# One step of a recurrent network beside an attention layer: first-stage terms in halves, head sums in another stage

**Profile.** The page is one execution under the profiler, slowest core; times in us unless marked ns, Lnnn a source line. Parts: engine busy times, 40 slices in busy tenths (PEclk is TensorE's granted clock), DMA queues, the critical chain, the costliest instruction groups (busy, mean ns, idle before and its releaser), DMA issues.

```text
span 497.8 us, 21888 instructions; the slowest of 8 cores (494.4 to 497.8 us)
## 1 busy us (share of the span) xinstructions
PE 447.9 (90%) x6496; PEld 339.5 (68%) x6496; DVE 428.4 (86%) x2537; ACT 275.6 (55%) x1239; POOL 323.5 (65%) x698
## 2 busy tenths in 40 slices
PE   0499999999999999999999999999999967699995
PEld 0498777766776677677767766776677645377774
DVE  2799999999999999999999999999999934799961
ACT  1456764565666566655665566566555432365651
POOL 1449884477877887877688678867885755023443
PEclk9999999555555555555555555555555569799999
DMA  7970000000020011001000200020002002514341
GB/s 160 335 271 3 3 4 4 23 5 3 4 66 3 3 25 46 2 4 45 24 3 4 55 15 3 3 68 2 5 3 67 3 2 66 165 66 149 113 164 65
DMA packets 10406, 25.56 MB, mean 51 GB/s; under 512 B 1712, under 2 KB 1712, under 8 KB 9904
## 3 DMA queue, kind: packets, MB, share of 16 engines
q1 hardware_dynamic: 9712, 23.60, 15.3%
q10 hardware_dynamic: 576, 0.56, 0.6%
HBM read 15.77 MB, written 8.39 MB: 49 GB/s over the span
## 4 chain that ended last, share of the span: by engine, by line
PE 44%; DVE 24%; issue 14%; POOL 8%; ACT 6%; DMA 2%; POOLq 1%; ACTq 0%; DVEq 0%
PE psum L537 17%; PE psum L525 12%; DVE tanh_delta L1071 5%; DVE stage_out L1029 5%; DVE psum L1048 5%; PE psum L643 5%; POOL pd_part L1338 3%; PE psum L600 3%; DMA bias_col<-bias_c 2%; PE psum L452 2%; ACT tanh_f L799 2%; POOL head_rms L1348 2%; ACT tanh_step L799 1%; PE psum L620 1%; DVE x_tile L1044 1%
## 5 line engine op out<-in xcount | busy, mean ns | idle before, releaser
L537 PE MATMUL psum<-tanh_delta,coup_hi 128*128 128x16 f16 x4096 | 151.6, 175 | 12.2 <-DVE tanh_delta L1071 5.3
L537 PEld LDWEIGHTS psum<-tanh_delta,coup_hi 128*128 128x128 f16 x4096 | 129.5, 105 | 25.4 <-DVE tanh_delta L1071 18.8
L799 ACT ACTIVATE tanh_f<-stage_out 128x32 f32<-128x32 f32 x384 | 71.8, 226 | 115.2 <-DVE stage_out L1029 114.7
L537 PEld LDWEIGHTS psum<-tanh_moved,coup_lo 128*128 128x128 f16 x1000 | 59.7, 123 | 74.5 <-issue 69.0
L1029 DVE TENSOR_TENSOR stage_out<-psum,known 128x32 f32<-128x32 f32 x512 | 82.7, 188 | 7.8 <-issue 1.3
L537 PE MATMUL psum<-tanh_moved,coup_lo 128*128 128x16 f16 x1000 | 75.2, 186 | 1.2 <-DVE stage_out L1029 0.7
L525 PE MATMUL psum<-wqkv_lo,xg_hi 128*128 128x512 f32 (+1 forms) x114 | 76.1, 697 | 0.0
L1338 POOL TENSOR_TENSOR pd_part<-p_part,drive 128x64 f32<-128x64 f32 x192 | 59.3, 323 | 23.6 <-ACT p_part L789 22.6
L525 PE MATMUL psum<-wqkv_hi,xg_lo 128*128 128x512 f32 (+1 forms) x125 | 73.8, 639 | 0.0
L525 PE MATMUL psum<-wqkv_hi,xg_hi 128*128 128x512 f32 (+1 forms) x132 | 73.0, 618 | 0.0
L1048 DVE SCALAR_TENSOR_TENSOR psum<-stage_out,psum 128x64 f32<-128x64 f32 x320 | 68.8, 222 | 1.6 <-issue 1.4
(11 more groups left out here) (147 smaller groups left out, 889.6 us busy)
## 6 DMA issues: line engine op xcount, KB each, us to landing
v_scratch<-v_row SPq DMA_DIRECT2D x16, 256.0 KB
x_all<-v_scratch SPq DMA_DIRECT2D x8, 512.0 KB, 4.2
wqkv_f<-w_qkv SPq DMA_DIRECT2D x1, 3072.0 KB, 26.0
x_all<-x_T SPq DMA_DIRECT2D x4, 512.0 KB, 25.7
wemb_f<-w_emb SPq DMA_DIRECT2D x1, 2048.0 KB, 16.6
x_scratch<-x_row SPq DMA_DIRECT2D x8, 256.0 KB
x_in<-x_scratch SPq DMA_DIRECT2D x8, 256.0 KB, 5.0
out<-wemb_f SPq DMA_DIRECT2D x8, 256.0 KB, 4.2
```

The costliest lines, as they stand in the source:

```text
L537: mm = pe.matmul(ps_chunk(chunk), w[:, k, chunk * P:(chunk + 1) * P], x[:, k, :], start=(anew and k == 0 and chunk % 2 == 0), stop=(k == C ...
L799: act.activation(tanh_of(n)[:, half], stage_in(n)[:, half], ACT.Tanh, scale=to_q[s]).then_inc(tanh_f32_ready, 1)
```

**Old kernel.**

- time, median of 3 runs (lowest to highest): 498.71 us (498.65 to 499.66)
- the profiled execution: its own time, its span on the slowest core: 499.45 us, 497.8 us
- spans of the 8 cores: 494.4 to 497.8 us
- granted TensorE clock by core (core 1, the profiled one, is the lowest): 0.814, 0.667, 0.986, 0.986, 0.984, 0.984, 0.986, 0.984
- busy share on the slowest core: PE, DVE, POOL, ACT: 90%, 86%, 65%, 55%
- `gather` (L1029), 512 operations of 32 columns: 82.7 us busy, 188 ns each
- adds to `base` and to the sum for p that read `stage_out` (L1048), 320 of 64 columns: 68.8 us busy, 222 ns each
- sums of `pd_part` on POOL (L1338), 192: 59.3 us busy, 323 ns each
- chain of waits, shares of the span: PE, DVE, issue, POOL, ACT: 44%, 24%, 14%, 8%, 6%

**Task.**

```python
def _derivative(q, p, drive, coupling, bias):
    i_couple = jnp.tanh(q) @ coupling.T                 # coupling 512 x 512
    dq = q - q ** 3 / 3.0 - p + drive + i_couple + bias
    dp = EPSILON * (q + ALPHA - BETA * p)
    return (dq, dp)
# one step: four derivatives, each at a q and p built from the last one; then
#   q, p = clip(q + DT/6 (dq1 + 2 dq2 + 2 dq3 + dq4)), the same for p
x = x + recurrence(cond, cond, x)                       # x: 128 rows x 64 steps x 512
# attention over the 64 steps of a row, 16 heads of 32:
xn = _rms_norm(x, g_norm) * (1.0 + scale) + shift       # scale, shift = cond @ W_emb + b_emb
q, k, v = xn @ W_qkv;  q, k = _rms_norm(q), _rms_norm(k)   # by head
o = softmax(q k^T / sqrt(32)) v
x = x + o + o @ W_out
```

**Change tried.**

`own0` and the `known` tile of the first stage are computed in two halves of 32 columns, and `gather` waits for its half alone. The `add_to_p` of the first stage goes to the start of the second. The head sums go from the second stage to the third (one slot later), and the second stage has one order in all steps. In the third stage the start of `base[3]` stands behind `find_own` where there are head sums; `add_to_p(t, 1)` is in this stage in all steps. In the fourth stage `add_to_p(t, 2)` stands ahead of the tanh differences and `add_to_p(t, 3)`, which makes `p_raw`, behind `find_own`, in all steps. The wide slots and two copies of the projections have other places.

```diff
@@ -308,6 +308,11 @@
 
             return tanh_f32[n % 2] if n % STAGES else tanh_step[n // STAGES % 2]
 
+        def known_count(n, h):
+
+            t, s = divmod(n, STAGES)
+            return (STAGES + 1) * t + (s + 2 if s else h + 1)
+
         def stage_in(n):
 
             return q_first if n == 0 else stage_out[(n - 1) % STAGES]
@@ -351,12 +356,12 @@
         XG_AT, HI_AT, LO_AT = [3, 4], [5, 9], [9, 13]
         TURN_AT, ROW_SQ_AT, MEAN_AT, ROW_AT, RMS_AT = [6, 7, 8, 9], 14, 17, 18, 18
 
-        QKV_AT, WIDE_AT, MOVED_FROM = 10, (10, 11, 16, 17, 18, 20, 21, 22), 2
+        QKV_AT, WIDE_AT, MOVED_FROM = 10, (10, 16, 20, 24, 26, 28, 30, 36), 2
         PRODUCTS = 3 * C
-        QK_COPY_AT, V_COPY_AT = [21, 22, 30, 31], [42, 43]
+        QK_COPY_AT, V_COPY_AT = [21, 22, 31, 32], [42, 43]
         QK_ADD_AT, V_ADD_AT = [22, 23, 33, 34], [46, 47]
 
-        HEAD_SQ_AT, HEAD_SUM_AT, HEAD_ROOT_AT, HEAD_NORM_AT = [23, 25, 34, 38], [25, 29, 37, 41], [26, 30, 38, 42], [28, 32, 40, 44]
+        HEAD_SQ_AT, HEAD_SUM_AT, HEAD_ROOT_AT, HEAD_NORM_AT = [23, 25, 34, 38], [26, 30, 38, 42], [26, 30, 38, 42], [28, 32, 40, 44]
         QT_AT, KT_AT, QT_COPY_AT, KT_COPY_AT = [31, 32, 33, 34], [44, 45, 46, 47], [35, 39], [49, 51]
         DRIVE_AT, LASTS = [26, 27, 27, 29], KT_COPY_AT[1] + 1
 
@@ -1027,7 +1032,7 @@
                 half = slice(h * HALF, (h + 1) * HALF)
                 dve.wait_ge(coupled, 2 * n + h + 1)
                 dve.tensor_tensor(stage_out[n % STAGES][:, half], ps_couple[h], known[n % 2][:, half],
-                                  ALU.add)._wait_ge(known_ready, n + 1).then_inc(input_ready, 1)
+                                  ALU.add)._wait_ge(known_ready, known_count(n, h)).then_inc(input_ready, 1)
 
             def clip_q(t):
 
@@ -1080,7 +1085,7 @@
 
                 dve.wait_ge(base_ready, n + 1)
                 dve.tensor_tensor(known[n % 2][:, :], base[:, n % STAGES, :], own[:, :],
-                                  ALU.subtract)._wait_ge(own_ready, n + 1).then_inc(known_ready, 1)
+                                  ALU.subtract)._wait_ge(own_ready, (STAGES - 1) * (n // STAGES) + n % STAGES).then_inc(known_ready, 1)
 
             def stage0(t):
 
@@ -1099,33 +1104,28 @@
                     split_coupling()
                 dve.wait_ge(q1_ready, t + 1)
                 add_to(base0[:, :], q1[:, :], GAIN[0][0], pd_part[:, 0, :])._wait_ge(pd_ready, STAGES * t + 1).then_inc(base_ready, 1)
-                stt(own0[:, :], q1_sq[:, :], SQ_LIMIT if t else 0.0, q1[:, :], ALU.min if t else ALU.add,
-                    ALU.mult)._wait_ge(sq_ready, n + 1).then_inc(own_ready, 1)
+                for h in range(2):
+                    half = slice(h * HALF, (h + 1) * HALF)
+                    stt(own0[:, half], q1_sq[:, half], SQ_LIMIT if t else 0.0, q1[:, half], ALU.min if t else ALU.add,
+                        ALU.mult)._wait_ge(sq_ready, n + 1).then_inc(own0_ready, 1)
+                dve.wait_ge(base_ready, n + 1)
+                for h in range(2):
+                    half = slice(h * HALF, (h + 1) * HALF)
+                    dve.tensor_tensor(known[n % 2][:, half], base0[:, half], own0[:, half],
+                                      ALU.subtract)._wait_ge(own0_ready, 2 * t + h + 1).then_inc(known_ready, 1)
+
+            def stage1(t):
+
+                n = STAGES * t + 1
                 add_to_p(t, 0)
-                dve.wait_ge(base_ready, n + 1)
-                dve.tensor_tensor(known[n % 2][:, :], base0[:, :], own0[:, :], ALU.subtract)._wait_ge(own_ready, n + 1).then_inc(known_ready, 1)
-
-            def stage1(t):
-
-                n = STAGES * t + 1
-                for tile, j in heads_at(n):
-                    sum_heads(tile, j)
-                if not heads_at(n):
-                    add_to(base[:, 1, :], q1[:, :], GAIN[1][0], pd_part[:, 1, :])._wait_ge(pd_ready, STAGES * t + 2).then_inc(base_ready, 1)
-                    add_to_p(t, 1)
+                add_to(base[:, 1, :], q1[:, :], GAIN[1][0], pd_part[:, 1, :])._wait_ge(pd_ready, STAGES * t + 2).then_inc(base_ready, 1)
                 background(n)
                 tanh_change(n, 0)
                 tanh_change(n, 1)
                 find_own(n)
-                if heads_at(n):
-                    add_to(base[:, 1, :], q1[:, :], GAIN[1][0], pd_part[:, 1, :])._wait_ge(pd_ready, STAGES * t + 2).then_inc(base_ready, 1)
-                else:
-                    start_base2(t)
+                start_base2(t)
                 find_known(n)
-                if heads_at(n):
-                    start_base2(t)
-                else:
-                    end_base2(t)
+                end_base2(t)
 
             def start_base2(t):
 
@@ -1139,33 +1139,42 @@
             def stage2(t):
 
                 n = STAGES * t + 2
-                heads = heads_at(n - 1)
-                if heads:
-                    end_base2(t)
-                add_to(base[:, 3, :], q1[:, :], GAIN[3][0], pd_part[:, 3, :])._wait_ge(pd_ready, STAGES * t + 4).then_inc(base3_step, 1)
-                if t and not heads:
-                    add_x1(t - 1)
-                background(n)
-                tanh_change(n, 0)
-                tanh_change(n, 1)
-                find_own(n)
-                add_to(base[:, 3, :], stage_out[0][:, :], GAIN[3][1], base[:, 3, :])._wait_ge(base3_step, 2 * t + 1).then_inc(base3_step, 1)
-                find_known(n)
-                add_to_p(t, 1 if heads else 2)
-
-            def stage3(t):
-
-                n = STAGES * t + 3
-                heads = heads_at(n - 2)
-                dve.wait_ge(input_ready, 2 * n)
-                add_to(base[:, 3, :], stage_out[1][:, :], GAIN[3][2], base[:, 3, :])._wait_ge(base3_step, 2 * t + 2).then_inc(base_ready, 1)
-                add_to_p(t, 2 if heads else 3)
+                heads = heads_at(n)
+                if not heads:
+                    start_base3(t)
+                    if t:
+                        add_x1(t - 1)
+                for tile, j in heads:
+                    sum_heads(tile, j)
                 background(n)
                 tanh_change(n, 0)
                 tanh_change(n, 1)
                 find_own(n)
                 if heads:
-                    add_to_p(t, 3)
+                    start_base3(t)
+                else:
+                    add_to_p(t, 1)
+                find_known(n)
+                add_to(base[:, 3, :], stage_out[0][:, :], GAIN[3][1], base[:, 3, :])._wait_ge(base3_step, 2 * t + 1).then_inc(base3_step, 1)
+                if heads:
+                    add_to_p(t, 1)
+
+            def start_base3(t):
+
+                add_to(base[:, 3, :], q1[:, :], GAIN[3][0], pd_part[:, 3, :])._wait_ge(pd_ready, STAGES * t + 4).then_inc(base3_step, 1)
+
+            def stage3(t):
+
+                n = STAGES * t + 3
+                heads = heads_at(n - 1)
+                dve.wait_ge(input_ready, 2 * n)
+                add_to(base[:, 3, :], stage_out[1][:, :], GAIN[3][2], base[:, 3, :])._wait_ge(base3_step, 2 * t + 2).then_inc(base_ready, 1)
+                add_to_p(t, 2)
+                background(n)
+                tanh_change(n, 0)
+                tanh_change(n, 1)
+                find_own(n)
+                add_to_p(t, 3)
                 find_known(n)
                 if heads and t:
                     add_x1(t - 1)
```

More of the change, by code:

```diff
@@ L268, in fhn_attention_program @@
             sem(n) for n in ("issued_summed", "moved_ready", "moved_used", "ident_16_ready"))
-        sq_ready, own_ready, base_ready, known_ready = (
-            sem(n) for n in ("sq_ready", "own_ready", "base_ready", "known_ready"))
+        sq_ready, own0_ready, own_ready, base_ready, known_ready = (
+            sem(n) for n in ("sq_ready", "own0_ready", "own_ready", "base_ready", "known_ready"))
         q1_ready, p_ready, p_part_ready, p_sum_first, p_sum_step = (
@@ L1101, in stage0 @@
                 add_to(base0[:, :], q1[:, :], GAIN[0][0], pd_part[:, 0, :])._wait_ge(pd_ready, STAGES * t + 1).then_inc(base_ready, 1)
-                stt(own0[:, :], q1_sq[:, :], SQ_LIMIT if t else 0.0, q1[:, :], ALU.min if t else ALU.add,
-                    ALU.mult)._wait_ge(sq_ready, n + 1).then_inc(own_ready, 1)
-                add_to_p(t, 0)
+                for h in range(2):
+                    half = slice(h * HALF, (h + 1) * HALF)
+                    stt(own0[:, half], q1_sq[:, half], SQ_LIMIT if t else 0.0, q1[:, half], ALU.min if t else ALU.add,
+                        ALU.mult)._wait_ge(sq_ready, n + 1).then_inc(own0_ready, 1)
                 dve.wait_ge(base_ready, n + 1)
-                dve.tensor_tensor(known[n % 2][:, :], base0[:, :], own0[:, :], ALU.subtract)._wait_ge(own_ready, n + 1).then_inc(known_ready, 1)
+                for h in range(2):
+                    half = slice(h * HALF, (h + 1) * HALF)
+                    dve.tensor_tensor(known[n % 2][:, half], base0[:, half], own0[:, half],
```

(8 more changed lines are left out.)

**Predicted.** The prediction took the ring of gather, tanh, difference and product to bound the kernel: 9.0 us gained in the first stage, half lost waiting for POOL, other terms zero, leaving 4.5 us; likeliest 494.2 us, range 488.5 to 501.0.

**Outcome.** Change in run time: +1.2%.

The changed kernel takes 504.69 us (504.10 to 505.29) beside 498.68 us, a ratio of 1.0117 (95% interval 1.0099 to 1.0136): slower by about 5.8 us. The profiled execution spans 503.1 us on its slowest core (500.3 to 503.1 over the cores). Nearly all of it lies in the 64 steps: from the first clip of q to the last it is 378.5 us on the profiled core, beside 373.2.

A forecast was written before the change was run, and what follows sets the result against it.

The forecast's parts named there:

- the first stage waits for `known` and not for the products: First stage: products end at 297.96, yet the gather starts at 298.15, right behind `known`, which runs until 298.12.
- taking the addition to the p sum out from ahead of `known` frees 0.14 us a step: First stage, on DVE: frees 0.14 us, under the 0.19 that PE would allow; 9.0 us over 64 steps.
- the ring: The repeating loop of gather, tanh, difference and product, which the prediction took to set the pace.
- the step that the prediction read: The step whose first stage showed products ending at 297.96, `known` at 298.12 and the gather starting at 298.15.
- I take that as even: First stage: the halves add two operations, but the first gather waits for one half only; counted as no net effect.
- half of the gain would survive the wait for POOL in the second stage: Second stage: `base[1]` waits for POOL; half of the steps taken as bound so, leaving 4.5 of 9.0 us.
- p, made later, would cost less than the gain: Steps without head sums: `p_raw` some 0.4 us later; its outweighing the gain thought less likely; slower overall given 0.22.
- these 505 us: Contrary case: 0.2 us of late p reaches the ring in 32 steps, first gain lost in all; about 505 us.
- everything that POOL makes of p comes later: On POOL, which idles 0.61 us for `p_raw`: its parts of p come later; 0.2 us assumed to reach the ring.
- the head sum costs nothing one stage later: Head sums moved from second to third stage: they fill the same gap one stage later, counted as zero.
- the wide slots cost nothing new: Moved wide slots of the projections: no new cost, counted as zero.

**Why the prediction was wrong.**

It forecast 494.2 us and a gain of 4.5; measured was 504.7 us and a loss of 5.8. The main cause of the loss is that p is made later: the change moves `p_raw`, the last link of the p sum, behind the tanh differences in the steps without head sums, and the parts that POOL makes of p then reach DVE too late. With `p_raw` put back early and all else of the change kept, the kernel took 499.96 us.

- **That the first stage waits for `known` and not for the products** was right. That taking the addition to the p sum out from ahead of `known` frees 0.14 us a step, 9.0 us in all, was not: with the first stage changed alone that stage became 0.07 us shorter, 4.3 us in 63 steps. The 0.14 us is the distance of two starts, what the addition takes of DVE; `known` reads `own0` and has to wait for its end besides. In the kernel before `known` starts 0.26 us after `own0` with the addition between (median), and in the later stages 0.26 us after `own` with nothing between and 0.27 us with one operation: the addition cost the ring next to nothing. It did only where it was late itself, because POOL had not yet made what it reads, in 20 of 63 steps; the step that the prediction read was one of these (0.35 us from `own0` to `known`). With the first stage changed alone the way from `base` to the gather became 0.13 us shorter in these 20 steps and 0.05 us in the others. Those 0.05 us are the halves', of which the prediction said "I take that as even": a half of `own0` takes 0.187 us in the record where the whole took 0.219, and the first half of `known` starts 0.22 us after it. The Trainium skill, in "Perfetto Trace Analysis", section "Optimizing Scalar/DVE Operations", says that breaking up instructions may let work finish sooner where ScalarE or VectorE is not saturated but causes bubbles on other engines, and that each operation has an overhead per instruction. The trace agrees with both: the gather came earlier, if by little, with DVE busy for 86% of the span, and the second half of `own0` starts 0.09 us after the first, where the operation behind the whole one started 0.13 us after it.

- **That half of the gain would survive the wait for POOL in the second stage** failed too. With the first stage changed alone the kernel measured 499.84 us beside 499.05 us, no gain at all, and POOL was the smaller reason: DVE's recorded waits for the parts of p rose from 1.7 to 3.1 us. The larger one is a term that the prediction put at nothing, the place where the addition goes instead: it and the ones pushed on by it stand at the ends of other stages, and these grew, the second from 1.55 to 1.70 us in steps with head sums, the third from 1.50 to 1.61 us in the others. In the change the additions stand in part elsewhere, so this split holds for the kernel with the first stage changed alone.

- **That p, made later, would cost less than the gain** is the step that turned the sign, and it is the main cause of the result. The prediction named the way, gave it 505 us, and set it aside because "steps with head sums have lived with that order already". Late p alone, in the steps without head sums, took the kernel before from 499.23 to 506.42 us; taken back out of the changed kernel, it left 499.96 us. Steps with head sums had not lived with it for nothing. The p that a step makes late is read in the step behind it, and of the nine waits of DVE for parts of p in the kernel before (t = 5, 16, 24, 32, 40, 43, 51, 56, 59) all but the first lie right behind a step with head sums. They lie in steps without head sums; where two steps with head sums follow each other there was none, and there the kernel before had `base[1]` behind `find_own`, where a late part holds up less. The change puts it ahead of the differences in all steps. That this order is the reason was not tried by itself. And the first 14 steps have no head sums at all; among them are those in which POOL splits the projection weights in every slot, and these (t = 3 to 8) took 6.2 to 6.9 us each instead of 5.7 to 6.4, half of the loss of all steps. That these 505 us lie so near the measured time is partly luck: the estimate counts 32 steps without head sums where there are 38, spreads the loss evenly, and leaves out the head sums.

- **How late p becomes time** was left open as "everything that POOL makes of p comes later". For the most part it is POOL's queue. In a step with background work (t = 5) `p_state` starts about 0.5 us later, then comes a background operation of 0.73 us, then the parts: over all steps DVE's waits for them went from 1.7 to 12.4 us. With the same late p but the parts ahead of the background these waits were gone and the kernel took 490.58 us. As that is below the kernel before as well, the new order gives more than late p had cost, and how much of the 14 us is late p's is not shown. The Trainium skill states in "PSUM — Partial Sum Buffer", section "Engine vs sequencer instructions", that the queues of ScalarE, VectorE and GpSimdE are strict first in, first out; the trace agrees: in step t = 5 of the changed kernel `pd_part` starts at 50.09, behind a `wqkv_lo` that began at 49.41 and is 0.73 us long, though what it needs of ACT was done at 49.42 (ACT's row, not shown).

- **That the head sum costs nothing one stage later** was wrong, by the smaller part. Moved alone, with the order of operations that goes with it, it made the kernel before 2.6 us slower. The third stage of steps with head sums grew from 1.33 to 1.50 us, as one addition more stands behind its tanh differences, but their second stage shrank by as much (4.0 us more and 3.9 less in all). What remains is the root on POOL, 1.67 us long, which begins later and holds up `p_state` and the first base of the next step: the first stages took 3.2 us more, of which the fourth gave 1.6 back.

- **That the wide slots cost nothing new** held: with them back in their old places the changed kernel took 505.64 us beside 504.69 us, no less.

What stays open: how the rest of the loss, about 0.2% with `p_raw` put back early, is shared among head sums, first stage and their interplay. Late p, late head sums and the first stage, each changed alone in the kernel before, come to 10.7 us where the whole change cost 5.8, so no split of it is shown.

**What to carry to other kernels.**

An operation moved off a critical stage is not gone; in a chain of dependent sums it pushes the whole chain by one place, and the place that matters is that of the last link which another engine waits for. Before moving such a link, follow it through the other engine's queue to the first reader on the ring, and count the unrelated work that stands in that queue between them. It can be cheaper to reorder that queue than to shave operations: here one call moved in POOL's program took 14 us from the changed kernel, the finest cut of the first stage alone nothing. And before an operation is priced by the distance of starts, look at what stands on both sides of it: between a result and its reader a short independent operation can cost nothing.

**What the runs showed of the hardware.**

- The clock granted to TensorE made no difference to the recurrence. In the run of the kernel before, core 1 had a granted clock of 0.50 in the eight steps t = 33 to 40, the lower of the two levels (1.2 GHz), and core 2 one of 1.00 (2.4 GHz); they take 47.35 us each for these steps, although the profile has PE busy for over 90% of that time on both. Busy time of PE is here no sign that its clock sets the pace.
- Two DVE operations of 64 columns start 0.13 us apart where the second does not read the first's result, while each is 0.21 to 0.22 us in the record. Where it reads it, it starts 0.26 us after it, 0.03 us after its end (38 times in the kernel before); one independent operation between the two makes that 0.27 us. A pair of halves takes 0.28 to 0.29 us from the first start to the last end.
- On POOL a power of 128 by 8 numbers (the root of the head sums) takes 1.67 us, five times an addition of 128 by 64 (0.32 us) and longer than a whole stage of the ring.
